# Two embedding tables held by columns on chip, each column copied through a register offset, in place of 0/1 products

### What is the reference?

```python
h = relu(dense @ W0 + b0)                      # 13 -> 512
h = relu(h @ W1 + b1)                          # 512 -> 256
b_mlp_out = h @ W2 + b2                        # 256 -> 128
emb = vmap(lambda tbl, idx: tbl[idx])(emb_tables, emb_indices)
T = concatenate([b_mlp_out[:, None, :], transpose(emb, (1, 0, 2))], axis=1)
Z = einsum('bnd,bmd->bnm', T, T)               # 27 x 27 products of a sample
Z_flat = Z[:, row, col]                        # 351 of them, above the diagonal
return concatenate([b_mlp_out, Z_flat], axis=1) @ Wp + bp     # 479 -> 512
```

### Which lines change?

Tables 24 and 25 are now both held in SBUF, transposed: 128 features down the partitions, 6250 columns of four bytes. The set-up loads one table after the other through a staging area (which is vecT's space), transposes 50 cuts of each on TensorE, and VectorE and ScalarE copy the results in turn. Indices for both are clamped on VectorE, turned into one line by matmuls and scaled to byte offsets by ScalarE. Per tile ScalarE copies 128 columns of table 24 and VectorE 128 columns of table 25 straight into vecT: an engine loads a run of offsets into registers, and then issues one instruction of 128 partitions by four bytes for each sample. Some of a tile's columns are copied ahead, in the tail of the tile before it, the others in portions between the copies of the groups; the first tile's all come after its groups. The 0/1 matrices, their comparisons and matmuls are gone. The gathers fall from 392 to 377: table 24's 16 go, and the first tile of slot 1 now gathers table 23 as well.

```diff
+    AHEAD_ACT, AHEAD_DVE = (28, 20), (16,)
+    STEP_ACT = ((18, 9, 18, 9, 17, 9), (9, 18, 9, 18, 9, 17))
+    STEP_DVE = ((14, 23, 14, 23, 14, 24), (23, 14, 23, 14, 24, 14))
...
+        columns = [sb(f"columns{h}", [P, VOCAB]) for h in range(len(HELD))]
+        stage = vecT_all[:, :, :, :].rearrange("p s b n -> p (s b n)")[0:CUT, 0:CUTS * D]\
+            .rearrange("p (c d) -> p c d", d=D)
...
+            for k in range(CUT_LOADS):
+                load(0, k)
+            for k in range(CUT_LOADS):
+                sp.wait_ge(stage_turned, min(TURNS, -(-(k + 1) * LOADED // GROUP)))
+                load(1, k)
...
-                for n in [n for k in range(GROUPS) for n in pool_tables(s, k)]:
+                for n in [n for k in range(GROUPS) for n in (group_tables(k) if t < SLOTS else pool_tables(s, k))]:
...
-            hot_rows(0, 0, AHEAD * SET)
+            for h in range(len(HELD)):
+                for c in range(CUTS):
...
+                    mm = pe.transpose(turn_banks[g % TURN_BANKS][:, place * CUT:(place + 1) * CUT], stage[:, c, :],
+                                      ident[0:CUT, 0:CUT])
...
+            pe.wait_ge(columns_dve, ALL_TURNS // 2)
+            pe.wait_ge(columns_act, ALL_TURNS // 2)
...
-                            if k < SETS - AHEAD:
-                                hot_rows(i, (AHEAD + k) * SET, (AHEAD + k + 1) * SET)
...
-                    pe.wait_ge(hot_copied, SLOTS * (i + 1))
+                    pe.wait_ge(picked_act, SLOTS * i + s + 1)
+                    pe.wait_ge(picked_dve, SLOTS * i + s + 1)
...
+            def load_picks(i, s, first, count):
+                _, picks = nc.values_load_multi_w_load_instructions(
+                    column_idx[0][:, bass.ds(i, 1), s, first:first + count].rearrange("a b p -> a (b p)"),
+                    engines=[mybir.EngineType.Activation], min_val=0, max_val=(VOCAB - 1) * ELEMENT,
...
+            def pick(s, first, picks):
+                for p, column in enumerate(picks):
+                    made = act.activation(vecT[s][:, first + p, 1 + BY_ACT:2 + BY_ACT].bitcast(u8),
+                                          columns[0][:, :].bitcast(u8)[:, bass.ds(column, ELEMENT)], ACT.Copy)
+                return made
...
+            def tile(i, s, late):
+                for k in range(GROUPS):
+                    g = GROUPS * s + k
+                    if k < len(STEP_ACT[s]) and not late:
+                        first = sum(AHEAD_ACT) + sum(STEP_ACT[s][:k])
+                        picks = load_picks(i, s, first, STEP_ACT[s][k])
+                    if s == 0:
+                        mlp_copy(i, k)
+                    if g % 2:
...
+                    if k < len(STEP_ACT[s]) and not late:
+                        made = pick(s, first, picks)
+                        if k == len(STEP_ACT[s]) - 1:
+                            made.then_inc(picked_act, 1)
+                if late:
+                    for first in range(0, P, LOAD):
+                        made = pick(s, first, load_picks(i, s, first, LOAD))
+                    made.then_inc(picked_act, 1)
+
+                after = (i, 1) if s == 0 else (i + 1, 0)
+                pick_ahead(*after, 0)
+                act.wait_ge(turned, SLOTS * i + s + 2)
...
+                pick_ahead(*after, 1)
+                act.wait_ge(projected, SLOTS * i + s + 1)
...
+            tile(0, 0, True)
+            tile(0, 1, False)
+            with act.Fori(1, STEPS) as i:
                 for s in range(SLOTS):
+                    tile(i, s, False)
...
-                for k in range(SET):
-                    made = dve.tensor_scalar(hot[0:CUT, (q % RING) * SET + k, :],
-                                             hot_row[0:CUT, bass.ds(i, 1), :, :].rearrange("q i s p -> q (i s p)"),
-                                             cut_row[0:CUT, q * SET + k:q * SET + k + 1], None, ALU.is_equal)
...
+            def pick(s, first, picks):
+                for p, column in enumerate(picks):
+                    made = dve.tensor_scalar(vecT[s][:, first + p, 1 + BY_DVE:2 + BY_DVE].bitcast(u8),
+                                             columns[1][:, :].bitcast(u8)[:, bass.ds(column, ELEMENT)], one[:, :], None,
+                                             ALU.mult)
+                return made
```

More of the change, by code:

```diff
@@ L49, in recommender_kernel @@
     LOAD = 32
[L50 to L53, removed]
+    ELEMENT = 4
+    ROW_BYTES = ELEMENT * D
+    BY_ACT, BY_DVE = TABLES - 2, TABLES - 1
+    GATHERED = TABLES - 2
+    BY_ROW = GATHERED - 2
+    LOCAL = TABLES - BY_ROW
+    PIECES = [(0, 2), (2, 13), (13, TABLES)]
+    AHEAD_ACT, AHEAD_DVE = (28, 20), (16,)
+    STEP_ACT = ((18, 9, 18, 9, 17, 9), (9, 18, 9, 18, 9, 17))
+    STEP_DVE = ((14, 23, 14, 23, 14, 24), (23, 14, 23, 14, 24, 14))
+    for ahead, step in ((AHEAD_ACT, STEP_ACT), (AHEAD_DVE, STEP_DVE)):
+        assert all(sum(ahead) + sum(step[s]) == P for s in range(SLOTS))
     CUT = 125
     CUTS = VOCAB // CUT
[L56 to L61, removed]
+    assert CUT * CUTS == VOCAB
     CUT_LOADS = 5
     LOADED = CUTS // CUT_LOADS
+    TURNS = -(-CUTS // GROUP)
+    HELD = (BY_ACT, BY_DVE)
+    ALL_TURNS = TURNS * len(HELD)
+    TURN_BANKS = 4
     EVEN = CUT // 16 * 16
@@ L73, in group_tables, with group_of, first_of @@
     def group_tables(k):
-        return range(k * GROUP, min(PICKED, (k + 1) * GROUP))
+        return range(k * GROUP, min(GATHERED - 1, (k + 1) * GROUP)) if k < GROUPS - 1 else range(GATHERED - 1, GATHERED)
+    def group_of(n):
+        return n // GROUP if n < GATHERED - 1 else GROUPS - 1
+    def first_of(k):
+        return group_tables(k)[0]
     def pool_tables(s, k):
@@ L93, in recommender_kernel @@
         ident = sb("ident", [P, P])
[L94 to L102, removed]
-        near_start = sb("near_start", [1, STEPS, P], i32)
[L104 to L110, removed]
+        raw_idx = sb("raw_idx", [P, TABLES, TILES], i32)
+        clamped = sb("clamped", [P, TABLES, TILES])
+        table_i = sb("table_i", [P, GATHERED], i32)
+        table = sb("table", [P, GATHERED])
+        table_plus = sb("table_plus", [P, GATHERED, TILES])
+        row_idx = sb("row_idx", [P, GATHERED, TILES], i32)
+        below = sb("below", [P, LOCAL, TILES])
+        local = sb("local", [P, LOCAL, TILES])
+        one = sb("one", [P, 1])
+        near_start = sb("near_start", [1, STEPS, P], i32)
+        column_idx = [sb(f"column_idx{h}", [1, STEPS + 1, SLOTS, P], i32) for h in range(len(HELD))]
+        columns = [sb(f"columns{h}", [P, VOCAB]) for h in range(len(HELD))]
+        column_parts = [columns[h][:, :].rearrange("d (p c) -> d c p", c=CUTS) for h in range(len(HELD))]
         dense_sb = sb("dense_sb", [P, TILES, FEATURES])
@@ L122, in recommender_kernel @@
         wp_pair = sb("wp_pair", [PAIRS + 1, CHUNKS, OUT])
-        rows = [sb(f"rows{s}", [P, PICKED, D]) for s in range(SLOTS)]
-        vecT = [sb(f"vecT{s}", [P, P, N]) for s in range(SLOTS)]
+        rows = [sb(f"rows{s}", [P, GATHERED, D]) for s in range(SLOTS)]
+        vecT_all = sb("vecT", [P, SLOTS, P, N])
+        vecT = [vecT_all[:, s, :, :] for s in range(SLOTS)]
+        stage = vecT_all[:, :, :, :].rearrange("p s b n -> p (s b n)")[0:CUT, 0:CUTS * D]\
+            .rearrange("p (c d) -> p c d", d=D)
         prod = sb("prod", [P, N + HALF, Q])
@@ L135, in recommender_kernel @@
         mlp_ps = ps("mlp_ps", [P, 512])
-        hot_ps = ps("hot_ps", [P, 512])
-        dense_ps = [mlp_ps, hot_ps]
+        spare_ps = ps("spare_ps", [P, 512])
+        dense_ps = [mlp_ps, spare_ps]
+        flat_ps = [trans_ps[k][:, :, :].rearrange("p a b -> p (a b)") for k in range(2)]
+        near_ps = [gram_ps[:, h, :] for h in range(2)]
+        turn_banks = [flat_ps[0], flat_ps[1], pair_ps[:, :], out_ps[:, :]]
         idx_loaded = [sem(f"idx_loaded{k}") for k in range(len(PIECES))]
@@ L153, in recommender_kernel @@
         idx_ready = sem("idx_ready")
[L154 to L164, removed]
+        local_ready = sem("local_ready")
+        one_ready = sem("one_ready")
+        idx_turned = sem("idx_turned")
+        idx_copied = sem("idx_copied")
+        stage_loaded = [[sem(f"stage_loaded{h}_{k}") for k in range(CUT_LOADS)] for h in range(len(HELD))]
+        stage_turned = sem("stage_turned")
+        columns_dve = sem("columns_dve")
+        columns_act = sem("columns_act")
+        picked_dve = sem("picked_dve")
+        picked_act = sem("picked_act")
+        idx_padded = sem("idx_padded")
         near_gathered = sem("near_gathered")
@@ L212, in _, with load @@
                 sp.dma_start(raw_idx[:, first:last, :], idx_columns[:, first:last, :]).then_inc(idx_loaded[k], 16)
-            sp.dma_start(near_raw, indices[BY_ROW:BY_ROW + 1, :]).then_inc(near_loaded, 16)
-            for k in range(CUT_LOADS):
+            def load(h, k):
                 cuts = slice(k * LOADED, (k + 1) * LOADED)
                 for a, b in ((0, EVEN), (EVEN, CUT)):
```

(191 more changed lines are left out.)

143 lines of the change are left out of this document (20 added, 123 removed).

### Where does the old version spend its time?

How to read it: one execution, slowest core, us unless ns; L and a number is a source line. 1 busy time by engine, 2 the same in 40 slices (tenths; PEclk the granted TensorE clock), 3 DMA queues, 4 the chain that set the end, 5 groups by cost and what they waited for, 6 DMA issues and landing times.

```text
span 510.6 us, 16008 instructions
## 1 busy us (share of the span) xinstructions
PE 439.0 (86%) x5778; PEld 327.1 (64%) x5778; DVE 234.7 (46%) x587; ACT 123.2 (24%) x230; POOL 374.0 (73%) x400
## 2 busy tenths in 40 slices
PE   4579793798989999998989896998789987799966
PEld 2467672477766767686757775686566856567644
DVE  6976252353444526353545343453525525354234
ACT  3002230123322313223312331223213222123221
POOL 6777777777777777777777777777777777777760
PEclk9799997999999999999999999999989999999989
DMA  9984333343434343433334343333433334343330
GB/s 209 247 160 63 53 78 53 56 75 54 75 52 74 54 64 65 73 53 54 73 54 74 54 75 52 75 54 52 74 57 72 54 53 73 54 74 54 74 52 21
DMA packets 23325, 36.83 MB, mean 72 GB/s; under 512 B 11824, under 2 KB 13744, under 8 KB 23183
## 3 DMA queue, kind: packets, MB, share of 16 engines
q0 software_dynamic: 12544, 25.72, 33.7%
q1 hardware_dynamic: 5492, 4.84, 4.2%
q10 hardware_dynamic: 5276, 6.13, 3.8%
HBM read 32.45 MB, written 4.19 MB: 72 GB/s over the span
## 4 chain that ended last, share of the span: by engine, by line
POOL 73%; issue 23%; PE 2%; DMA 1%; POOLq 0%; ACT 0%; DVE 0%; DVEq 0%
POOL rows L256 73%; DMA rows<-in_L_rec_emb_tables_dram,row_idx 1%; PE out_ps L355 1%; PE gram_ps L337 0%; DMA raw_idx<-in_r_emb_indices_dram 0%; PE hot_ps L282 0%; POOLq L80 0%; PE out_ps L342 0%; PE trans_ps L325 0%; ACT out_sb L453 0%; ACT vecT L425 0%; PE pair_ps L350 0%; PE gram_ps L350 0%; DVE row_idx L481 0%; DVE table_plus L477 0%
## 5 line engine op out<-in xcount | busy, mean ns | idle before, releaser
L256 POOL DMA_INDIRECT rows<-in_L_rec_emb_tables_dram,row_idx x392 | 373.1, 952 | 121.3 <-issue 119.2
L282 PE MATMUL hot_ps<-hot,hot_table 125*128 125x256 f32 x850 | 216.6, 394 | 9.1 <-DVE hot L510 9.0
L282 PEld LDWEIGHTS hot_ps<-hot,hot_table 125*128 125x128 f32 x850 | 158.0, 196 | 49.0 <-issue 27.1
L510 DVE TENSOR_SCALAR hot<-hot_row,cut_row 125x256 f32 (+1 forms) x435 | 134.3, 374 | 28.0 <-PE hot_ps L282 27.1
L543 DVE COPY vecT<-trans_ps 128x512 f32<-128x512 f32 (+1 forms) x56 | 59.5, 1062 | 132.8 <-PE trans_ps L325 132.8
L425 ACT ACTIVATE vecT<-trans_ps 128x512 f32<-128x512 f32 (+1 forms) x56 | 60.5, 1079 | 127.5 <-PE trans_ps L325 127.5
L325 PE MATMUL trans_ps<-ident,rows 128*128 128x128 f32 x400 | 64.2, 278 | 23.1 <-DMA rows<-in_L_rec_emb_tables_dram,row_idx 15.4
L337 PE MATMUL gram_ps<-vecT 128*27 128x27 f32 x4096 | 59.5, 194 | 24.0 <-ACT vecT L412 7.6
L325 PEld LDWEIGHTS trans_ps<-ident,rows 128*128 128x128 f32 x400 | 50.2, 142 | 37.8 <-issue 18.4
L337 PEld LDWEIGHTS gram_ps<-vecT 128*27 128x27 f32 x4096 | 48.4, 104 | 38.8 <-issue 21.5
L559 DVE STREAM_TRANSPOSE prod<-gram_ps 128x864 f32<-128x864 f32 x16 | 17.3, 1083 | 74.3 <-PE gram_ps L337 74.3
(11 more groups left out here) (46 smaller groups left out, 113.4 us busy)
## 6 DMA issues: line engine op xcount, KB each, us to landing
rows<-in_L_rec_emb_tables_dram SPq DMA_DIRECT2D x1024, 0.5 KB
rows<-in_L_rec_emb_tables_dram,row_idx POOLq DMA_INDIRECT x392, 2.5
out_dram<-out_sb ACTq DMA_DIRECT2D x16, 256.0 KB, 3.1
hot_table<-in_L_rec_emb_tables_dram SPq DMA_DIRECT2D x5, 560.0 KB
hot_raw<-in_r_emb_indices_dram ACTq DMA_DIRECT2D x1, 1024.0 KB, 9.0
w_sb<-in_L_rec_W_dram ACTq DMA_DIRECT2D x1, 512.0 KB
wp_pair<-in_L_rec_Wp_dram SPq DMA_DIRECT2D x14, 26.0 KB
hot_table<-in_L_rec_emb_tables_dram SPq DMA_DIRECT2D x5, 65.0 KB
```

The lines of the kernel that those rows point to most:

```text
L256: pool.indirect_dma_start(out=rows[s][:, n, :], out_offset=None, in_=table_rows, in_offset=bass.IndirectOffsetOnAxis(ap=row_idx[:, n, t:t ...
L282: mm = pe.matmul(hot_ps[:, 0:SLOTS * P], hot_table[:, c, :], hot[0:CUT, c % (RING * SET), :], start=(c == 0), stop=(c == CUTS - 1))
L510: made = dve.tensor_scalar(hot[0:CUT, (q % RING) * SET + k, :], hot_row[0:CUT, bass.ds(i, 1), :, :].rearrange("q i s p -> q (i s p)"), cut ...
```

### How long did it take before?

| | before |
|---|---|
| time, median of 3 runs | 512.57 us (512.39 to 514.0) |
| time of the profiled execution | 512.45 us, span 510.6 us |
| mean granted TensorE clock | 0.977 of full speed |
| busy: PE, PEld | 439.0 us (86%), 327.1 us (64%) |
| busy: DVE, ACT | 234.7 us (46%), 123.2 us (24%) |
| busy: POOL | 374.0 us (73%) |
| chain that ended last | POOL 73%, issue 23%, PE 2%, DMA 1% |
| moved by DMA | 36.83 MB; 209, 247, 160 GB/s in the first three of 40 slices, then 52 to 78 |

### What was predicted before the run?

The prediction took GpSimd's gathers to bound the kernel: 512.6 us, less 18.8 for fewer gathers, less 1 for work behind the last gather, plus 8 for the start, about 501 us; range 490 to 548.

### Faster or slower?

Run time went up by 52.2%.

The changed kernel takes 780.26 us (median of 4 runs, 779.66 to 783.46), the kernel before 512.86 us beside it: 1.522 times as long, 95% interval 1.517 to 1.527. It is slower by 267 us.

What follows compares the result with a forecast made beforehand.

Steps and rivals of the forecast that it cites:

- Fewer gathers, 18.8 us off the path: On GpSimd, taken to set the end: 15 of 392 gathers go, at 1.25 us each, taking 18.8 us off the path.
- A column at 0.10 to 0.13 us, its register included: On ScalarE and VectorE: each copied column costs 0.10 to 0.13 us with its register, 13 to 17 us a tile.
- It fits, beside some 7 us of older ScalarE work: Per tile: 13 to 17 us of columns beside some 7 us of older ScalarE work fit inside GpSimd's 29.5 us.
- warning of about 550 us: ScalarE columns at 0.17 us or more, register load included: about 31 us a tile outlasts the gathers; slower overall given 0.34.
- The start, 8 us: Before steady tiles: second table loaded, both turned, first tile's columns copied late, fourth tile's gathers probably wait; 8 us charged.

### Why was the prediction wrong?

**Fewer gathers, 18.8 us off the path.** The prediction took GpSimd's gathers as what sets the end. They did fall from 392 to 377 at the same 0.94 us. The gain was worth nothing, since GpSimd was no longer what the end waited for: it stood still for 224 us until TensorE had freed its buffers, where before it had waited for another engine for about 2 us.

**A column at 0.10 to 0.13 us, its register included.** This is the step that failed: the load of the register was put at next to nothing, without a row that priced it. The copies alone hit that figure: 0.13 us each on VectorE (23 in 3.13 us) and 0.10 on ScalarE (18 in 1.81 us). The register was not in it. Before each portion the engine's sequencer loads the offsets, and the engine runs dry meanwhile: loads that begin at a place that is no multiple of four took 5.2 us for 23 offsets and 3.2 us for 14, 0.22 us an offset, more than the copy that they serve. A tile's loads on VectorE came to 21 us, and a tile took 45.4 us, where the prediction had the columns fit inside the 29.5 us of a tile's gathers. The rows shown of the kernel before held no such load by a computing engine.

That these loads are the main cause was shown by leaving them out: with one offset loaded for a whole portion, and all 4096 copies kept, the kernel took 542.25 us, so they carry about 238 of the 267 us (up to some 18 of the 238 may be the shorter loop's). More than half of that is only the place where a load begins. Portions of 14 and 23 begin at places such as 30, 53 or 67; when nothing was changed but to begin each load at the multiple of four below, the kernel took 640.81 us, 139 us less. With the counts in fours as well it took 611.3 us. With the loads kept and nearly all of the loop's copies left out it still took 597.53 us. How the 69 us between the 611.3 and the 542.25 us divide between the cheaper loads that are left and the loop's end was not tried.

**It fits, beside some 7 us of older ScalarE work.** The prediction set a tile's columns and that older work against the 29.5 us of the tile's gathers, on ScalarE; its warning of about 550 us was for ScalarE too, at a column of 0.17 us or more with its register load. The engine that set the pace was VectorE: with ScalarE's loads alone put in fours (start and count a multiple of four) the kernel took 783.32 us, much as before that edit; with VectorE's alone, 680.47 us. There ScalarE came on the chain in VectorE's place, at 38.6 us a tile, so its bound did not hold either. The warning named the right mechanism, a register load inside the column's price, but not the engine that came first, and it was far too small: on VectorE the copy took 0.13 us and the loads, 21 us for a tile of 128, another 0.16 us a column. The top of the range, 548 us, lay beside that warning.

**The start, 8 us.** The prediction charged that for the second table's set-up and the first tile's late columns; it was too small. The turning of the first tile's products began 28.9 us later than before (92.5 and 63.6 us). VectorE's copy of that tile's last group began only 4.4 us later (61.22 and 56.79 us); the other 24.5 us lie behind it, where the first tile's 128 columns are copied late, with their loads. When each portion loaded one offset, 22.3 of the 28.9 us remained. With tiles then at 29.7 us in place of 29.2, this is what keeps even that kernel 29 us slower than the one before.

**Side effect.** TensorE lost the 216.6 us of 0/1 matmuls and waits more; its mean granted clock fell from 0.977 to 0.651 (by the trace's clock records 547 us at the lower of its two levels, 1.2 GHz, and 26 us before), and its share of the chain rose from 2 to 16%. It is not the main cause: with one load per portion the mean clock was 0.728 and most of the loss was gone. What it costs by itself was not tried.

### What carries over to other kernels?

Price a register-addressed copy as two instructions in one line: the copy on the engine, and the load of its register on the sequencer, during which the engine gets nothing new. Look for "issue" gaps ahead of the runs and for the sequencer's own row by source line; neither shows as busy time. If such loads are needed, let each begin at a multiple of four values, and put the work on the engine that has the time for loads and copies together.

### What did the runs show of the hardware?

A register load of 4-byte values from SBUF cost 0.22 us a value when its first value's place was no multiple of four (24 values: 5.37 us) and about a quarter of a microsecond for four values otherwise (24 values: 1.61 us). The Trainium skill, "Runtime: NRT & Kernel Launch", section "Instruction fetch mechanics", gives about 200 ns a register for such loads; the page speaks of loads from HBM. The trace agrees for the badly placed loads and differs by a factor of three for the others. One value alone took 0.31 us (median of the 110 loads of VectorE in the kernel with one offset to a portion).

A loop's end became dear with the long loop. Two pieces of the changed kernel's chain, in order of time (start, duration, what):

```profile
415.61 3.14 issue
418.86 1.60 DVEq L594
```

The 3.14 us lie between VectorE's last copy of a step and the first load of the next. On its sequencer the branch at the loop's end began at 415.54 us and the next instruction, a register operation, at 418.74 us, 3.2 us later, with 573 instructions from one branch to the next. With one offset to a portion there were 331, and the same pair lay 0.3 us apart; in the kernel before it was 0.2 us with 94. At six such ends this is up to some 18 us, which no run took away alone. The same section of the Trainium skill says that a taken branch to code outside the fetched window stalls until it is fetched. The dependence on the loop's length agrees with that, and so does the traffic on the instruction queue (all engines): 1.04 MB in the changed kernel, 0.63 MB with one offset to a portion, 0.06 MB before. That it is the cause is argued, not shown.
